# A DLRM tower kernel on eight cores: gathers paced by product jobs, three products at the head of each slot, eight of fourteen jobs split

## The chip, the cores and the metric

The program runs on all 8 cores of one Trainium2 chip. Each core takes 256 of the 2048 samples, and no core needs anything of another. The metric is device time in microseconds (us) of the slowest core.

## The reference

For each sample, 39 rows of 16 numbers are gathered from 39 tables (x, "features"). Two layers of a compressed interaction network follow, and then three small dense layers:

```python
e = stack([tbl_0[ids[:, 0]], ..., tbl_38[ids[:, 38]]], axis=1)      # (2048, 39, 16)
def _cin_layer(h, h0, W, b):
    z = einsum('bhd,bmd->bhmd', h, h0).reshape(b, h*m, d)
    return relu(einsum('oc,bcd->bod', W, z) + b)
y0 = _cin_layer(e, e, W0, b0)                  # 39*39 products into 128 outputs
hidden, direct0 = y0[:, :64], y0[:, 64:]
direct1 = _cin_layer(hidden, e, W1, b1)        # 64*39 products into 128 outputs
z = sum(concat([direct0, direct1]), axis=-1)   # over the 16 numbers of an embedding
h = relu(concat([z, dense_ctx]) @ W_top1 + b_top1)
h = relu(h @ W_top2 + b_top2); y = h @ W_top3
```

All of it is float32.

## The kernel before, in words

**Tiles and slots.** A core's samples go in 9 tiles: 16, seven times 32, and 16 samples. A tile's matmuls have 16 columns a sample, so 512 columns (256 in tiles 0 and 8). The work is written as slots t = 0 to 8. Slot t does layer 1 of tile t (ten jobs p0 to p9) and layer 0 of tile t + 1 (four jobs q0 to q3), and prepares x of tile t + 2 (job x0). `ORDER` is the order of the 15 jobs in a slot; slot 0 has its own, `ORDER_FIRST`. `ZJ` lists all p and q jobs in order, tile 0's q jobs ahead of slot 0 (`HEAD`). Every engine walks the same order.

**A job.** A q job: TensorE's `broadcast` (L697) makes sums of two features in PSUM (bb), ScalarE's `squares` (L503, L506) squares them into z. A p job: VectorE's `product` (L604) multiplies xm (features, repeated over partitions, loaded by DMA) with y2 (the hidden outputs of layer 0, spread over partitions by TensorE's `spread`, L706) into z. Both: TensorE's `weigh` multiplies z with weights and adds into y0p (q jobs) or y1p (p jobs). Each of these two is one PSUM tensor, used for one tile after another. `weigh` of ("p", 0) of a tile waits on s_r1, until `layer1_out` (L524) of ScalarE has read the tile before out of y1p; `weigh` of ("q", 0) does the same with `layer0_out` (L517, L518). A job has two chunks of 128 rows, but q3 has one.

**Whole and split.** A whole job's weighing is a float32 matmul for each chunk (L725; the trace holds two records for each). A split job's z is parted in a high half zh and a low half zl, and three fast matmuls for each chunk (L735, L736, L742) take the place of the float32 one. The high half is a pass of ScalarE (L506 for squares, L569 for products), the low half a subtraction on VectorE or GpSimd (L359; `has_low`, `on_pool`). VectorE makes the low half of the job two places back in `ZJ` (`LOW_LAG`). Slots 0 and 1 split q3 alone, slots 2 to 7 split q1, q3, p3, p5, p7 and p9, with the low halves of p3 and p7 on GpSimd. q3 is weighed as one matmul of parts that lie in its spare rows (L732; L356 on VectorE).

**TensorE's order.** At the place i of `ZJ` it issues a spread if i is 2 or 5 places after the slot's first job (`Y_SPREAD_AT`), then the broadcast of job i if that is a q job, and then weighs all jobs up to i - 5 (`LAG`; 3 in slot 0). z has 9 buffers (`NZ`), so a product can be at most 9 jobs ahead of the weighing. zh and zl have 6 (`NS`), bb has 2 (`NB`).

**ScalarE's and VectorE's side lists.** ScalarE runs `layer1_out` of tile t - 1 after the job of index 5 in slot t (`Y1_AT`), `layer0_out` of tile t + 1 at index 12 (`Y0_AT`), and `x_high` at the place of x0, index 9. VectorE runs `x_low` at index 12 (GpSimd does it for tiles 6 to 8), `y_low` and `sum_direct0` at 13, and `sum_direct1` at 7.

**How features arrive.** GpSimd's `gather` (L443) is an indirect DMA of 128 rows into xg; a tile needs 10 (5 in tiles 0 and 8). Tiles 0 to 2 are gathered at once, and tile t + 3 during slot t, one or two gathers after each of products p0 to p7. SyncE then issues: `store` (L392, xg to DRAM, after all gathers of the tile), `fetch` (L398, DRAM to xf), and `load` (L408, DRAM to xm, four DMAs of 640 KB, each partition group reading the same rows). Tiles 0 and 1 (`TURNED`) take another way to xf: `turn` (L382), one small DMA for each gather. From xf, `x_high` and `x_low` (L490, L365) make xt, on which the broadcasts work. The order on SyncE's queue is store(u), fetch(u), load(u - 1); after the load in round u = 3 come the weights of the top layers, 1 MB.

## Time and profile before

| | us |
|---|---|
| median of 3 runs | 251.35 (249.18 to 253.56) |
| the profiled execution | 249.67 |
| its span, first to last instruction, slowest core (core 2) | 247.9 |
| spans of the eight cores | 239.6 to 247.9 |
| TensorE busy, of the span | 211.0 (85%) |
| VectorE | 156.4 (63%) |
| GpSimd | 121.0 (49%) |
| ScalarE | 96.5 (39%) |

Times in the rows are microseconds from a core's first instruction. A row of the timeline reads: start, duration, engine, line, operation, what it writes <- what it reads, the shape, how many such instructions in a row, and in brackets the idle time of the engine ahead of it and what ended that. PE is TensorE, DVE VectorE, ACT ScalarE, POOL GpSimd, SPq the queue of SyncE. "remote" stands where the trace doesn't name what ended a wait. Where a matmul follows a float32 one, its recorded duration holds the end of the other's work too.

### The profile page before, as it was taken

The page shows a single profiled execution, that of the slowest core. Times are in us where ns is not written, and L with a number is a line of the kernel's source. Part 1 is how long each engine was busy: PE and PEld are TensorE (multiplying, and loading weights), DVE is VectorE, ACT ScalarE, POOL GpSimd, SP SyncE. Part 2 cuts the span into 40 slices and gives each one's busy share as a digit, 9 for nine tenths or more (in the row PEclk, how much of TensorE's full clock was granted, in tenths as well). Part 3 has the DMA queues.
Part 4 walks back from the last instruction along what each step waited for, and adds up shares of the span by engine and source line. Part 5 has one row for each costly group of instructions (what it writes and reads, how often), then busy time and mean ns, then how long its engine had stood idle before and what let it go on. Part 6 is the DMA issues. An engine that isn't in the chain of part 4 may idle for free.

```text
span 247.9 us, 2161 instructions; the slowest of 8 cores (239.6 to 247.9 us)
## 1 busy us (share of the span) xinstructions
PE 211.0 (85%) x720; PEld 132.6 (54%) x720; DVE 156.4 (63%) x168; ACT 96.5 (39%) x134; POOL 121.0 (49%) x103
## 2 busy tenths in 40 slices
PE   0228116569999999999999999999999999998996
PEld 0217105336744545566466646655665566566985
DVE  2133207034795398789967886886698669957802
ACT  2127021052522425345635635364535344424612
POOL 3778775504385067817883888478004301603300
PEclk9999755759999999999999999999999999999999
DMA  6484746671389958953694589289859995000000
GB/s 126 115 230 102 132 89 115 108 169 18 45 118 189 262 55 117 209 101 51 147 207 67 61 199 189 39 73 195 159 57 109 198 186 96 3 0 0 0 0 4
DMA packets 29546, 26.89 MB, mean 108 GB/s; under 512 B 15292, under 2 KB 19444, under 8 KB 29534
## 3 DMA queue, kind: packets, MB, share of 16 engines
q1 hardware_dynamic: 26542, 24.64, 54.6%
q0 software_dynamic: 2560, 0.66, 3.8%
q10 hardware_dynamic: 432, 1.45, 1.8%
q8 instruction: 6, 0.10, 0.2%
q14 instruction: 6, 0.05, 0.1%
HBM read 25.96 MB, written 0.66 MB: 107 GB/s over the span
## 4 chain that ended last, share of the span: by engine, by line
PE 75%; another core or an unknown queue 9%; ACT 4%; DVE 4%; DMA 3%; issue 2%; POOL 1%; SPq 1%; ACTq 0%
PE y1p L725 32%; PE y0p L725 12%; PE y1p L742 5%; PE y1p L735 5%; PE y1p L736 5%; PE bb L697 5%; DMA qb<-in_qb 3%; DVE z L604 2%; ACT z L503 2%; PE y L706 1%; PE y0p L763 1%; PE bb L777 1%; ACT ph L541 1%; PE y0p L735 1%
## 5 line engine op out<-in xcount | busy, mean ns | idle before, releaser
L443 POOL DMA_INDIRECT xg<-in_table,idx x80 | 83.2, 1040 | 60.7 <-DVE z L604 41.9
L604 DVE TENSOR_TENSOR z<-xm,y 128x1024 f32<-128x1024 f32 (+1 forms) x90 | 95.7, 1098 | 15.3 <-PE y L706 11.1
L725 PE MATMUL y1p<-z,w1s 128*128 128x512 f32 (+1 forms) x232 | 98.5, 557 | 0.7 <-ACT r L524 0.7
L725 PEld LDWEIGHTS y1p<-z,w1s 128*128 128x128 f32 x232 | 44.9, 195 | 35.6 <-issue 30.4
L359 POOL TENSOR_TENSOR zl<-z,zh 128x1024 fp32r<-128x1024 f32 (+1 forms) x15 | 33.0, 2200 | 45.8 <-ACT zh L569 45.5
L503 ACT ACTIVATE z<-bb 128x1024 f32<-128x1024 f32 (+2 forms) x35 | 28.5, 838 | 51.0 <-PE bb L697 37.1
L569 ACT ACTIVATE zh<-z 128x1024 fp32r<-128x1024 f32 (+1 forms) x32 | 30.3, 951 | 35.1 <-DVE z L604 35.1
L697 PE MATMUL bb<-xt,sel 103*128 103x512 f32 (+1 forms) x61 | 29.3, 558 | 13.7 <-DVE xt L365 8.4
L725 PE MATMUL y0p<-z,qw 128*128 128x512 f32 (+1 forms) x84 | 38.1, 589 | 0.0
L359 DVE TENSOR_TENSOR zl<-z,zh 128x1024 fp32r<-128x1024 f32 (+1 forms) x23 | 26.0, 1132 | 6.2 <-ACT zh L569 6.2
L725 PEld LDWEIGHTS y0p<-z,qw 128*128 128x128 f32 x84 | 18.0, 216 | 15.1 <-issue 12.6
L697 PEld LDWEIGHTS bb<-xt,sel 103*128 103x128 f32 x61 | 12.6, 215 | 24.0 <-issue 17.2
L735 PE MATMUL y1p<-zh,ph 128*128 128x512 f32 (+1 forms) x64 | 24.5, 389 | 0.0
L611 DVE TENSOR_TENSOR yhl<-r,yhl 64x512 fp32r<-64x512 f32 (+1 forms) x9 | 9.0, 999 | 24.1 <-ACT r L518 19.0
L736 PE MATMUL y1p<-zh,pl 128*128 128x512 f32 (+1 forms) x64 | 23.1, 366 | 0.0
L706 PE MATMUL y<-yhl,sel 128*128 128x512 f32 (+1 forms) x18 | 10.3, 582 | 9.8 <-issue 9.8
L517 ACT ACTIVATE yhl<-y0p,bias 64x512 fp32r<-64x512 f32 (+1 forms) x9 | 5.7, 636 | 33.0 <-PE y0p L732 16.1
L742 PE MATMUL y1p<-zl,ph 128*128 128x512 f32 (+1 forms) x64 | 18.4, 369 | 0.0
L356 DVE TENSOR_TENSOR zh<-z,zh 32x512 fp32r<-32x512 f32 (+1 forms) x9 | 5.6, 624 | 17.4 <-ACT zh L506 14.2
L735 PEld LDWEIGHTS y1p<-zh,ph 128*128 128x128 f32 x64 | 12.0, 188 | 5.2 <-issue 3.3
L736 PEld LDWEIGHTS y1p<-zh,pl 128*128 128x128 f32 x64 | 12.1, 189 | 2.4 <-issue 0.5
L742 PEld LDWEIGHTS y1p<-zl,ph 128*128 128x128 f32 x64 | 11.5, 188 | 2.1
(63 smaller groups left out, 127.7 us busy)
## 6 DMA issues: line engine op xcount, KB each, us to landing
xm<-feature_rows SPq DMA_DIRECT2D x24, 640.0 KB, 15.7
xm<-feature_rows SPq DMA_DIRECT2D x8, 256.0 KB
xm<-feature_rows SPq DMA_DIRECT2D x4, 384.0 KB
xg<-in_table,idx POOLq DMA_INDIRECT x80
w1s<-in_w ACTq DMA_DIRECT2D x2, 640.0 KB
xm<-feature_rows SPq DMA_DIRECT2D x4, 320.0 KB, 6.7
feature_rows<-xg SPq DMA_DIRECT2D x7, 80.0 KB
t1s<-in_t SPq DMA_DIRECT2D x1, 512.0 KB
```

The source lines that it names most:

```text
L359: engine.tensor_tensor(zl[to], z[at], zh[to].bitcast(F32), ALU.subtract).then_inc(s_lo, 1)
L443: pool.indirect_dma_start(xg[:, k, :], None, table, bass.IndirectOffsetOnAxis(idx[:, k:k + 1], 0))\
L503: last = act.activation(z[at], added, ACT.Square)
L569: act.activation(zh[split_used((t, job))], z[used((t, job))], ACT.Copy).then_inc(s_hi, 1)
L604: dve.tensor_tensor(z[at], xm[:, t % 2, 2 * j:2 * j + 2, c], y2[:, v, c].unsqueeze(1).to_broadcast([P, 2, cols(t)]), ALU.mult).then_inc(s_ ...
L611: dve.tensor_tensor(yhl[direct, c], r0[hidden, c], yhl[hidden, c].bitcast(F32), ALU.subtract)\
L697: mm = pe.matmul(sums(t, job)[:, j, 0:cols(u)], sel[0:KX, c * P:(c + 1) * P], xt[:, u % NX, 0:cols(u)], start=True, stop=True)
L706: pe.matmul(y2[:, v, 0:cols(u)], sel[:, (NQ + v) * P:(NQ + v + 1) * P], yhl[:, 0:cols(u)], start=True, stop=True).then_inc(s_y2, 1)
L725: mm = pe.matmul(y[:, c0], (qw if job[0] == "q" else w1s)[r, c, :], z[r, k, k0, c0], start=(c == 0), stop=(job[0] == "p" and c == NP1 - 1))
L735: pe.matmul(y[:, c0], wh[r, c, :], zh[r, ks, k0, c0], start=(c == 0), stop=False)
L736: pe.matmul(y[:, c0], wl[r, c, :], zh[r, ks, k0, c0], start=False, stop=False)
L742: mm = pe.matmul(y[:, c0], wh[r, c, :], zl[r, ks, k0, c0], start=False, stop=(job[0] == "p" and c == NP1 - 1))
```

## The change

- The order of a slot becomes p0, p1, p2, q0, q1, p3, q2, p4, q3, p5, p6, p7, p8, p9, x0, in slot 0 as well.
- In slots 2 to 7 the split jobs are q0, q1, q2, q3, p3, p5, p6 and p8, with the low halves of p3, p6 and p8 on GpSimd. Slots 0, 1 and 8 split what they did.
- Two tiles are gathered at once in place of three. The rest of the gathers form one list of which slot 0 takes 10 and each slot after it 12, spread over products p0 to p9 (p0 to p7 in slot 0). So tile 2 is gathered in slot 0, tile 3 and two gathers of tile 4 in slot 1, and the list ends in slot 5.
- Tile 1 is stored and fetched like the later ones; `turn` is left for tile 0. xm of tile 1 comes in one part.
- SyncE's order is store(u), fetch(u), load(u); the weights of the top layers follow load(3).
- `x_high` and `x_low` stand at the end of the slot (index 14), all `x_low` on VectorE, x_low(1) after the third product of slot 0. `layer0_out` stands at index 13; `layer1_out` keeps index 5, `Y_SPREAD_AT` its 2 and 5.

```diff
--- before.py
+++ after.py
@@ -57,28 +57,25 @@
-ORDER = [("q", 0), ("q", 1), ("p", 0), ("p", 1), ("q", 2), ("p", 2), ("q", 3), ("p", 3), ("p", 4),
-         ("x", 0), ("p", 5), ("p", 6), ("p", 7), ("p", 8), ("p", 9)]
-AHEAD = [("p", 0), ("p", 1), ("p", 2)]
-ORDER_FIRST = AHEAD + [job for job in ORDER if job not in AHEAD]
+ORDER = [("p", 0), ("p", 1), ("p", 2), ("q", 0), ("q", 1), ("p", 3), ("q", 2), ("p", 4), ("q", 3),
+         ("p", 5), ("p", 6), ("p", 7), ("p", 8), ("p", 9), ("x", 0)]
 LAST_Q = ("q", NQ // 2)
...
 LAST_P = ("p", NPJ - 1)
-GATHER_AHEAD = 3
-GATHERS_AT = (0, 0, 1, 1, 2, 3, 4, 5, 6, 7)
+FIRST_GATHERED = 2
+GATHERS_PER_SLOT = (10,) + (12,) * (NT - 1)
+GATHERS_AT = {10: (0, 0, 1, 2, 3, 4, 4, 5, 6, 7), 12: (0, 1, 2, 2, 3, 4, 5, 5, 6, 7, 8, 9)}
 POOL_FROM = 2
-POOL_LOW = POOL_LATE = [("p", 3), ("p", 7)]
+POOL_LOW = [("p", 3), ("p", 6), ("p", 8)]
 POOL_LAST = [("p", 1), ("p", 4), ("p", 7)]
-X_POOL = 6
 WHOLE_HEAD = [("q", 0), ("q", 1), ("q", 2)]
 WHOLE_EARLY = [job for job in ORDER if job != LAST_Q]
-WHOLE = WHOLE_LATE = [("q", 0), ("q", 2), ("p", 0), ("p", 1), ("p", 2), ("p", 4), ("p", 6), ("p", 8)]
+WHOLE = [("p", 0), ("p", 1), ("p", 2), ("p", 4), ("p", 7), ("p", 9)]
 WHOLE_LAST = [("p", 0), ("p", 2)]
@@ -87,15 +84,15 @@
 NX = 3
-TURNED = 2
+TURNED = 1
 W1_HALVES = (slice(0, NP1 // 2), slice(NP1 // 2, NP1))
-TURN_AT = (4,)
 Y_LOW_AT = 13
...
 TOP_LOAD_AT = 3
-Y0_AT = ORDER.index(LAST_Q) + LAG + 1
+Y0_AT = ORDER.index(LAST_Q) + LAG
 Y1_AT = 5
-X_LOW_AT = ORDER.index(("x", 0)) + 3
+X_LOW_AT = ORDER.index(("x", 0))
+X_SECOND_AT = 2
@@ -117,12 +114,8 @@
     return [NQ - 1] if job == LAST_Q else [2 * n, 2 * n + 1]
-def order(t):
-    return ORDER_FIRST if t == 0 else ORDER
 def load_parts(u):
-    return ((0, 2), (2, NG1)) if u == 0 else ((0, 4), (4, NG1)) if u == 1 else ((0, NG1),)
+    return ((0, 2), (2, NG1)) if u == 0 else ((0, NG1),)
 def parts(job):
@@ -137,7 +130,7 @@
-ZJ = [(t, job) for t in range(-1, NT) for job in order(t) if job[0] != "x" and tile_of(t, job) is not None]
+ZJ = [(t, job) for t in range(-1, NT) for job in ORDER if job[0] != "x" and tile_of(t, job) is not None]
 HEAD = [tj for tj in ZJ if tj[0] < 0]
@@ -151,16 +144,16 @@
     return out
-def by_slot(t, early, first, late, last):
-    return early if t < POOL_FROM else first if t < NT - GATHER_AHEAD else late if t < NT - 1 else last
+def by_slot(t, early, middle, last):
+    return early if t < POOL_FROM else middle if t < NT - 1 else last
 def whole(t, job):
-    return job in (WHOLE_HEAD if t < 0 else by_slot(t, WHOLE_EARLY, WHOLE, WHOLE_LATE, WHOLE_LAST))
+    return job in (WHOLE_HEAD if t < 0 else by_slot(t, WHOLE_EARLY, WHOLE, WHOLE_LAST))
 def on_pool(t, job):
-    return job in by_slot(t, [], POOL_LOW, POOL_LATE, POOL_LAST) and not whole(t, job)
+    return job in by_slot(t, [], POOL_LOW, POOL_LAST) and not whole(t, job)
 def has_low(t, job):
@@ -394,34 +387,30 @@
             def fetch(u):
-                sp.wait_ge(s_xt, u - 1)
+                if u >= 2:
+                    sp.wait_ge(s_xt, u - 1)
                 sp.dma_start(xf[:, u % 2, 0:cols(u)], rows(u).rearrange("(f s) d -> f (s d)", f=FPAD)[0:F, :])\
                   .then_inc(s_xf[u % 2], 16)
-            def load(u, chosen=(0, 1)):
+            def load(u):
                 if u >= 2:
...
                 for part, (g0, g1) in enumerate(load_parts(u)):
-                    for m in range(XG) if part in chosen else ():
+                    for m in range(XG):
                         one = rows(u).rearrange("(g m s) d -> m g (s d)", g=NG1, m=XG)[m:m + 1, g0:g1, :]
...
             store(0)
-            turn(1, range(TURN_AT[0]))
             sp.wait_ge(s_store[0], 16)
             load(0)
-            turn(1, range(TURN_AT[0], NG[1]))
-            store(1)
-            sp.wait_ge(s_store[1], 16)
-            load(1, (0,))
-            for u in range(2, NT):
+            for u in range(1, NT):
                 store(u)
...
                 fetch(u)
-                load(u - 1, (1,) if u == 2 else (0, 1))
+                load(u)
                 if u == TOP_LOAD_AT:
@@ -430,7 +419,6 @@
                     sp.dma_start(bt2s[:, :], bt2_d).then_inc(s_top, 16)
-            load(NT - 1)
             for part, columns in enumerate((slice(0, EARLY), slice(EARLY, B))):
@@ -448,27 +436,23 @@
             pool.wait_ge(s_index, 1)
-            for u in range(GATHER_AHEAD):
+            for u in range(FIRST_GATHERED):
                 for g in range(NG[u]):
                     gather(u, g)
-            done = 0
+            paced = [(u, g) for u in range(FIRST_GATHERED, NT) for g in range(NG[u])]
             for t in range(NT):
-                for n, job in enumerate(order(t)):
-                    if job[0] == "p" and t + GATHER_AHEAD < NT and job[1] in GATHERS_AT:
+                now = paced[:GATHERS_PER_SLOT[t]]
+                paced = paced[GATHERS_PER_SLOT[t]:]
+                for n, job in enumerate(ORDER):
+                    if job[0] == "p" and now:
                         pool.wait_ge(s_prod, N_PROD[t, job])
-                        for g in range(NG[t + GATHER_AHEAD]):
-                            if GATHERS_AT[g] == job[1]:
-                                gather(t + GATHER_AHEAD, g)
-                    if n == X_LOW_AT and X_POOL <= t + 2 < NT:
-                        pool.wait_ge(s_lo_p, done)
-                        x_low(pool, t + 2)
-                        pool.wait_ge(s_xt, t + 3)
+                        for ug, at in zip(now, GATHERS_AT[GATHERS_PER_SLOT[t]]):
+                            if at == job[1]:
+                                gather(*ug)
                     if tile_of(t, job) is not None and on_pool(t, job):
                         split_low(pool, t, job, s_lo_p)
-                        done = N_LO_P[t, job]
             for u in range(TURNED):
@@ -559,7 +543,7 @@
             for t in range(NT):
-                for n, job in enumerate(order(t)):
+                for n, job in enumerate(ORDER):
                     u = tile_of(t, job)
@@ -647,20 +631,20 @@
             for t in range(NT):
-                for n, job in enumerate(order(t)):
+                for n, job in enumerate(ORDER):
                     if job[0] != "x" and tile_of(t, job) is not None:
...
                             product(t, job)
-                        if t == n == 0:
+                        if t == 0 and n == X_SECOND_AT:
                             x_low(dve, 1)
...
                             split_low(dve, *ZJ[i], s_lo_v)
-                    if n == X_LOW_AT and t + 2 < min(NT, X_POOL):
-                        x_low(dve, t + 2)
                     if n == Y_LOW_AT and t + 1 < NT:
                         y_low(t + 1)
+                    if n == X_LOW_AT and t + 2 < NT:
+                        x_low(dve, t + 2)
                     if n == Y1_AT + 2 and t >= 1:
@@ -789,7 +773,7 @@
                 if i < len(ZJ):
-                    t, n = ZJ[i][0], order(ZJ[i][0]).index(ZJ[i][1])
+                    t, n = ZJ[i][0], ORDER.index(ZJ[i][1])
                     for v in range(NV):
```

## Rows read from the trace of the kernel before

**Rows 1.** The page: TensorE's busy tenths in 40 slices of the span, core 2.

```profile
PE   0228116569999999999999999999999999998996
```

**Rows 2.** Spans and granted clocks of the cores.

```profile
core 1: 246.0 us, clock 0.962
...
core 6: 245.3 us, clock 0.963
```

**Rows 3.** Timeline of ScalarE, core 2: evictions of y1p.

```profile
114.84 0.69 ACT L524 ACTIVATE r<-y1p,bias 128x512 f32<-128x512 f32 x1 [0.37 <-PE y1p L742]
137.90 0.69 ACT L524 ACTIVATE r<-y1p,bias 128x512 f32<-128x512 f32 x1 [0.37 <-PE y1p L742]
```

**Rows 4.** Timeline of core 2 in slots 2 and 3: a split job, ScalarE's passes.

```profile
105.85 0.40 PE L735 MATMUL y1p<-zh,ph 128*128 128x512 f32 x1
...
107.25 0.63 PE L697 MATMUL bb<-xt,sel 103*128 103x512 f32 x2
...
108.68 1.06 ACT L569 ACTIVATE zh<-z 128x1024 fp32r<-128x1024 f32 x1 [4.96 <-DVE z L604]
...
109.64 1.92 ACT L503 ACTIVATE z<-bb 128x1024 f32<-128x1024 f32 x2
```

**Rows 5.** The chain that ended last (start, us, what), core 2: two whole jobs.

```profile
118.38 3.43 PE y1p L725 x8
```

**Rows 6.** Timeline of core 2 at the start of tile 8's product jobs.

```profile
225.74 0.69 ACT L524 ACTIVATE r<-y1p,bias 128x512 f32<-128x512 f32 x1 [2.47 <-PE y1p L742]
...
226.48 1.13 PE L725 MATMUL y1p<-z,w1s 128*128 128x256 f32 x4 [0.66 <-ACT r L524]
```

**Rows 7.** Timeline of core 2: a spread and the products behind it.

```profile
85.34 0.80 PE L706 MATMUL y<-yhl,sel 128*128 128x512 f32 x1
...
86.27 2.35 DVE L604 TENSOR_TENSOR z<-xm,y 128x1024 f32<-128x1024 f32 x2 [4.21 <-PE y L706]
```

**Rows 8.** Groups of GpSimd by form, core 2: busy us, mean ns, idle before.

```profile
L443 POOL DMA_INDIRECT xg<-in_table,idx x80 | 83.2, 1040 | 60.7 <-DVE z L604 41.9 <-issue 18.2 <-ACT zh L569 0.3
L359 POOL TENSOR_TENSOR zl<-z,zh 128x1024 fp32r<-128x1024 f32 x12 | 28.6, 2383 | 34.9 <-ACT zh L569 34.7
```

**Rows 9.** Timeline of core 4 at the start.

```profile
32.09 0.63 ACT L490 ACTIVATE xt<-xf 39x512 fp32r<-39x512 f32 x1 [5.69 <-DMA xf<-xg]
...
33.58 1.19 PE L697 MATMUL bb<-xt,sel 103*128 103x512 f32 x2 [5.57 <-DVE xt L365]
...
39.19 0.59 PE L697 MATMUL bb<-xt,sel 103*128 103x512 f32 x1
41.57 0.38 SPq L392 DMA_DIRECT2D feature_rows<-xg  x1
...
46.40 0.63 ACT L490 ACTIVATE xt<-xf 39x512 fp32r<-39x512 f32 x1 [5.51 <-DMA xf<-feature_rows]
...
48.26 1.28 PE L697 MATMUL bb<-xt,sel 103*128 103x512 f32 x4
```

**Rows 10.** Timeline of core 1 at the start.

```profile
41.65 0.47 ACT L517 ACTIVATE yhl<-y0p,bias 64x256 fp32r<-64x256 f32 x1 [14.94 <-remote]
...
45.22 1.19 PE L697 MATMUL bb<-xt,sel 103*128 103x512 f32 x2 [1.45 <-DVE xt L365]
...
60.49 1.29 PE L697 MATMUL bb<-xt,sel 103*128 103x512 f32 x4
```

**Rows 11.** Timeline of core 2: the last gather of tile 3 and its store.

```profile
57.97 0.95 POOL L443 DMA_INDIRECT xg<-in_table,idx  x1 [0.30 <-issue]
60.35 0.38 SPq L392 DMA_DIRECT2D feature_rows<-xg  x1
```

**Rows 12.** Timeline of core 6 in slot 2: two evictions and the products between.

```profile
80.66 0.69 ACT L524 ACTIVATE r<-y1p,bias 128x512 f32<-128x512 f32 x1 [0.70 <-PE y1p L725]
...
84.48 2.35 DVE L604 TENSOR_TENSOR z<-xm,y 128x1024 f32<-128x1024 f32 x2 [13.54 <-DMA xm<-feature_rows]
...
111.29 0.69 ACT L524 ACTIVATE r<-y1p,bias 128x512 f32<-128x512 f32 x1 [0.37 <-PE y1p L742]
```

## The prediction

> **What bounds the kernel now.** I read the slices of the page first: TensorE is at 9 in nearly every slice from the tenth to the end [rows 1], so from about 56 us on it works without a pause, and only what it is given to do, or a new wait in its own queue, moves the end there. Next the spans of the cores: the page shows core 2, the slowest; cores 1 and 6 end 1.9 and 2.6 us before it [rows 2]. Then the evictions of y1p, one to a slot: 23.06 us lie between two of them [rows 3]. That is the length of a slot. TensorE fills it, so its matmuls are the price list. A split job of 512 columns is six matmuls, 105.85 to 107.25: 1.40 us [rows 4]. A whole one is four records: eight follow each other in 3.43 us, so 1.72 us [rows 5]. Splitting saves TensorE 0.31 us a job, and it costs ScalarE a second pass and VectorE or GpSimd a subtraction.
>
> **What is removed and added in a slot.** In slots 2 to 7, eight of fourteen jobs are split in place of six, which is q0 and q2 more. TensorE: 2 x 0.31 = 0.6 us less. If nothing else happened, a slot would take 22.45 us and six slots 3.5 us less (slot 7 weighs squares of the last, narrow tile, so a little less than that).
>
> **The order has a price that stands in no instruction.** All product jobs of a tile add into the one tensor y1p, and weigh(t, p0) waits until layer1_out has read the previous tile out of it. Before, q0 and q1 are weighed between (t-1, p9) and (t, p0), over 3 us of work that covers the eviction. Now p0 comes straight after p9, with only spread(t, 1) between. The trace has this case once: slot 8 has product jobs alone, and there ScalarE evicts tile 7 from 225.74 on, and TensorE goes on at 226.48 after 0.66 us of idle [rows 6]. That is the least a slot can now pay, in slots 1 to 7.
>
> It pays more where ScalarE is not at that place. layer1_out stands in ScalarE's list after the job of index 5. That was p2, a whole job, for which ScalarE does nothing; it is now p3, a split one, and behind q0 and q1, both split. I count from the start of spread(t, 0), with TensorE's own order (it weighs five jobs behind):
> - TensorE: spread 0.24; weigh p7, whole, to 1.96; broadcast q0 0.47 to 2.43; p8, split, to 3.85; broadcast q1 to 4.32; p9, whole, to 6.04; spread(t, 1) to 6.28. It could begin p0 at 6.28.
> - VectorE: the first product starts 0.9 us after the spread [rows 7], three more follow at 1.17 us each (two take 2.35) [rows 12]; p3 is done at about 5.6.
> - ScalarE: a pass over a 1024-wide tile takes 0.96 us in a row of two, 1.06 for the high part of a product [rows 4]. q0 needs two passes, 2.63 to 4.5; q1 two, 4.5 to 6.4; p3's high part to 7.4; then the eviction, 0.69 us [rows 3], to 8.1.
> So TensorE waits from 6.28 to 8.1, 1.8 us, in each of slots 2 to 6. Net of the 0.6 saved: +1.2 us a slot, +6.0 over five. Slot 1 splits nothing new and ScalarE is early: +0.7. In slot 7 the squares are half as wide, about 0.5 us a pass, so q0 and q1 take 2 us less; p3, its high part and the eviction give 6.9 against 5.8, a wait of 1.1, less 0.3 saved: +0.8. Slot 8 is as before. Sum of the slots: **+7.5 us**.
>
> **What stays covered.** GpSimd has 12 gathers in slots 1 to 4 (10 before) and three subtractions in place of two (x_low goes back to VectorE). With 1.04 us of work and the 0.30 between them, and 2.38 us a subtraction [rows 8], that is 16.1 + 7.1 = 23.2 us. In my slot of 24.3 us this fits; in one of 22.45 it would not, and would set the slot at 23.2. VectorE has ten products, four subtractions at about 1.2 and the small ones: near 21 us. Both are closer to the bound than before, but their results are due late: the low part of q2, the last that VectorE makes of the new ones, is ready some 4 us before TensorE asks for it. GpSimd's low part of p8 is done 2 us ahead.
>
> The subtraction of GpSimd runs beside VectorE's work at 2.38 us, with none of the twelve far from it [rows 8]. The Trainium skill (GPSIMD Engine Reference, Specifications) says that GpSimd's paths to SBUF are shared with VectorE and contend with its instructions that read two SBUF inputs; VectorE's added subtractions are of that kind. If GpSimd's three grew by half, that rule would make its slot 26.8 us in slots 2 to 4, about 7 us in all; by the row, which has such overlap in it already, nothing. The row gives 0, the rule an upper end.
>
> **The start.** Tile 1 is stored and fetched in place of ten small copies, and tile 2 isn't gathered ahead. The first is a small gain. Core 4's x_high(1) starts at 32.09 and its broadcast(0, q0) at 33.58 [rows 9], after ten copies that go out one by one; a store and a fetch take 4.83 us up to x_high (41.57 to 46.40, same rows) from the landing of the last gather, which both ways wait for. The gain lies between nothing and 2 us; an estimate of 1.7 puts the broadcast at 31.9, with three products ahead of it. The second costs. Tile 2's last gather waits for product p7 of slot 0, and x(2) must be there before broadcast(1, q0), or TensorE's queue stands. VectorE reaches p7 behind the subtraction of q3, which follows q3's broadcast. Before, that broadcast came 5.6 us after q0's (33.58 to 39.19) with p0 to p2 weighed between; now q0 and q1 are weighed between too, 3.6 us at the 1.8 of that stretch. So on core 4: q0 at 31.9, q3 at 41.1, ScalarE's two passes and the subtraction to 43.2, p7 done at 43.9. From there: gather to store 2.4 us [rows 11], store to x_high 4.8, high and low to the broadcast 1.9: 53.1, where it was 48.26 [rows 9]. p7 has been weighed and the spread made by then (1.1 us that were still to do before), so 3.8 to 4.0 us late. On core 1, where ScalarE starts tile 0 only at 41.65 and broadcast(0, q0) comes at 45.22 and broadcast(1, q0) at 60.49 [rows 10], VectorE makes three products before x_low(1) in place of one (+1.2), and the same steps from 46.4 end near 68.1: 7.6 less 1.1, 6.5 late. I take the middle of the two, **+5.2 us**; the bounds are 4.0 and 6.5.
>
> One thing comes back, on some cores: core 6 has 30.63 us between its evictions at 80.66 and 111.29, with products waiting 13.54 us for xm of tile 2, which shares the queues with the top layers' 1 MB [rows 12]. That load now goes out a slot before it is needed and the top layers' behind the next: 7.6 us back there, none on cores 0 to 3. Core 6: 245.3 + 4.0 + 7.5 - 7.6 = 249.2. Core 1: 246.0 + 5.2 + 7.5 = 258.7. The slowest core sets the time, and 249.67 is 1.8 above its span of 247.9, so 260.5 us. The profiled execution is 1.7 below the median of 251.35, inside the spread of the three runs, and I leave that.
>
> **Rivals.**
> - *The wait at the start vanishes (not slower).* Cores 0 to 3 lose time before 56 us because ScalarE's first eviction comes late, on core 1 by 14.94 us for a reason the trace can't name, and core 4 doesn't [rows 9, 10]. If that comes from the traffic of gathers and small copies at 24 to 40 us, which the change thins, all cores go as core 6: 249.2 + 1.8 = 251. For it: the stretch is full of transfers. Against: cores 4 to 7 have the same transfers and no such wait. It decides if the first eviction of y0p starts before 30 us on all cores.
> - *The eviction costs only 0.7 us a slot.* If ScalarE were at layer1_out in time, slots 1 to 7 give 7 x 0.7 - 3.5 = +1.4, and the time is 254.4. Against it stands the list order.
> - *Another engine or a transfer binds as well.* The fetch of tile 3 or 4 sits behind xm and the top layers' 1 MB, and a few microseconds are lost again in slot 2 or 3, as on core 6; or GpSimd grows as above: 264 to 268.
> - *Faster.* Only with the first rival and a start that loses nothing: 251 - 4 = 247 or below.
>
> **How the numbers follow.** Forecast 0.62; start waits vanish 0.18; eviction at 0.7 us 0.07; another binds 0.09; faster 0.04. A measurement of this kernel tells about 2% from no change, 5 us. Slower by over 2% is above 256.4: the forecast but for its lowest ends, and the worse case: 0.68. Within 2%: the two cases at 251 and 254 and what falls out of the others: 0.27. Faster: 0.05. The range goes from the 251 of the first rival to 265, where both start-up bound and a late fetch would add up.
>
> **What would show it.** In the profile after: TensorE idle before y1p L725 put down to the eviction of r, about 1.8 us in each of slots 2 to 6 and 0.7 in slot 1, 11 us in all; 24.2 to 24.4 us between evictions of y1p; ScalarE's eviction directly behind p3's high part. At the start a wait of TensorE's bb matmul for x_low of tile 2, 4 us or more, behind a gather released by product p7. No product waiting for xm in slot 2. I am wrong if slots take 23 us or less (then ScalarE isn't late, or the count of TensorE's work is off), if GpSimd's low parts are what TensorE waits for, or if the first eviction of y0p is early on every core.

## The result, and the profile after

The changed kernel takes 280.95 us (278.78 to 289.05, four runs) against 250.26 us (249.13 to 253.56) of the kernel before: a ratio of 1.118 (95%: 1.104 to 1.133), slower. Medians here are of all runs, while the ratios, and the gains against the changed kernel given below, are of the runs in which neither die was slowed by a lower granted clock: 278.78 and 280.12 us for the changed kernel, so that a gain is known to 1 or 2 us. The direction was the forecast one, the size was not: 260.5 us, and at most 265. The profiled execution took 280.12 us.

The cores of the changed kernel:

```profile
core 0: 278.3 us, clock 0.944
core 1: 266.6 us, clock 0.951
...
core 4: 275.4 us, clock 0.942
...
core 6: 266.7 us, clock 0.952
```

Core 2 was the slowest at 247.9; now it is core 0. The page of the changed kernel (core 0), TensorE in 40 slices, then four groups (busy, mean ns | idle before):

```profile
PE   0408009935999779687997799679897977999996
...
L709 PE MATMUL y1p<-z,w1s 128*128 128x512 f32 (+1 forms) x232 | 103.6, 578 | 10.5 <-ACT r L508 10.5
...
L681 PE MATMUL bb<-xt,sel 103*128 103x512 f32 (+1 forms) x61 | 31.6, 596 | 29.3 <-DVE xt L358 22.0
...
L595 DVE TENSOR_TENSOR yhl<-r,yhl 64x512 fp32r<-64x512 f32 (+1 forms) x9 | 18.3, 2028 | 14.2 <-ACT r L502 14.2
...
L690 PE MATMUL y<-yhl,sel 128*128 128x512 f32 (+1 forms) x18 | 10.7, 605 | 11.7 <-DVE yhl L595 11.7
```

(L709 was L725, L681 was L697, L690 was L706, L595 was L611, L508 was L524.) The row of nines [rows 1] is broken up. TensorE idles 10.5 us for the eviction, which was forecast (11). It idles 22.0 us for x_low, 19.5 of them before the first eviction of y1p and 2.4 in the two slots after it. And it idles 11.7 us for y_low (L595), which no step named; y_low itself has grown to a mean of 2028 ns, from 999 before.

How long is a slot? Evictions of y1p, core 1 of the changed kernel, ScalarE's timeline, to be read as [rows 3]:

```profile
89.21 0.69 ACT L508 ACTIVATE r<-y1p,bias 128x512 f32<-128x512 f32 x1
...
115.92 0.69 ACT L508 ACTIVATE r<-y1p,bias 128x512 f32<-128x512 f32 x1
...
142.63 0.69 ACT L508 ACTIVATE r<-y1p,bias 128x512 f32<-128x512 f32 x1
...
171.05 0.69 ACT L508 ACTIVATE r<-y1p,bias 128x512 f32<-128x512 f32 x1
```

26.7, 26.7 and 28.4 us, where 24.3 were forecast and 23.06 stood before. The same three slots by windows (length; busy us of PE, PEld, DVE, ACT, POOL; then the granted clock, the DMA share, GB/s):

```profile
89.20:115.90 26.70, 22.99 (x76) 14.20 (x76) 21.79 (x20) 13.17 (x17) 19.37 (x15) 1.00 0.79 141
115.90:142.60 26.70, 22.99 (x76) 14.20 (x76) 22.30 (x20) 13.06 (x17) 19.69 (x16) 1.00 0.75 127
142.60:171.00 28.40, 24.72 (x76) 14.78 (x76) 22.98 (x20) 13.06 (x17) 21.11 (x17) 0.94 0.66 113
```

TensorE is busy 22.99 of 26.70 us. The other 3.71 are two idles. Both are visible in core 0's timeline (from one eviction of y1p to the next, this is the fourth slot, 156.78 to 183.55):

```profile
172.55 3.58 DVE L595 TENSOR_TENSOR yhl<-r,yhl 64x512 fp32r<-64x512 f32 x1 [1.71 <-ACT r L502]
...
173.20 2.37 POOL L352 TENSOR_TENSOR zl<-z,zh 128x1024 fp32r<-128x1024 f32 x1
...
176.18 0.51 PE L690 MATMUL y<-yhl,sel 128*128 128x512 f32 x1 [2.15 <-DVE yhl L595]
...
182.60 1.06 ACT L553 ACTIVATE zh<-z 128x1024 fp32r<-128x1024 f32 x1
...
183.55 0.69 ACT L508 ACTIVATE r<-y1p,bias 128x512 f32<-128x512 f32 x1
...
184.29 1.98 PE L709 MATMUL y1p<-z,w1s 128*128 128x512 f32 x4 [1.60 <-ACT r L508]
```

*The eviction*: it begins as p3's high half (182.60) ends, and TensorE stands 1.60 us. A slot of 26.71 us less the forecast 22.45 of work and the 3.71 of idle leaves 0.55, so each idle costs about a quarter of a microsecond more than its length (below: its refill). The wait costs 1.85 us: the forecast 1.8, at its place.

*The spread*: it stands 2.15 us for y_low, VectorE's subtraction over 64 x 512, usually 0.69 us and here 3.58. GpSimd's low part of p8 (2.37 us) ends at 175.57, y_low 0.56 later. The next slot (core 0):

```profile
199.45 2.38 POOL L352 TENSOR_TENSOR zl<-z,zh 128x1024 fp32r<-128x1024 f32 x1 [3.48 <-DVE z L588]
...
200.46 1.92 DVE L595 TENSOR_TENSOR yhl<-r,yhl 64x512 fp32r<-64x512 f32 x1 [1.14 <-ACT r L502]
```

GpSimd ends at 201.83, y_low at 202.38, again 0.55 later, and the spread waits 1.6. The length that y_low has beyond GpSimd's end is the same on all cores (0.28 us for the half-wide last tile), so it isn't slowed; it makes no headway until that subtraction is over. It goes the other way too, here on core 0, where the first row holds two subtractions and GpSimd's takes 2.92 us:

```profile
208.37 2.35 DVE L352 TENSOR_TENSOR zl<-z,zh 128x1024 fp32r<-128x1024 f32 x2
...
210.03 2.92 POOL L352 TENSOR_TENSOR zl<-z,zh 128x1024 fp32r<-128x1024 f32 x1 [8.20 <-ACT zh L553]
```

The kernel before has it as well, so its trace could have told. On core 2 three of nine y_low are held (2.92, 0.80 and 1.42 us), the longest of them here:

```profile
103.76 2.92 DVE L611 TENSOR_TENSOR yhl<-r,yhl 64x512 fp32r<-64x512 f32 x1 [1.37 <-ACT r L518]
```

GpSimd's subtraction runs there from 103.76 to 106.13, and y_low ends 0.55 later; no one waited for it: TensorE took the spread at 109.04, 2.4 us after that, without an idle.

At the start, core 0 of the changed kernel:

```profile
34.51 0.32 SPq L392 DMA_DIRECT2D xf<-feature_rows  x1
34.88 4.79 SPq L402 DMA_DIRECT2D xm<-feature_rows  x4
39.62 0.63 ACT L474 ACTIVATE xt<-xf 39x512 fp32r<-39x512 f32 x1 [11.81 <-DMA xf<-feature_rows]
...
41.12 1.19 PE L681 MATMUL bb<-xt,sel 103*128 103x512 f32 x2 [12.22 <-DVE xt L358]
...
64.25 0.63 ACT L474 ACTIVATE xt<-xf 39x512 fp32r<-39x512 f32 x1 [7.95 <-DMA xf<-feature_rows]
...
65.75 1.19 PE L681 MATMUL bb<-xt,sel 103*128 103x512 f32 x2 [7.31 <-DVE xt L358]
```

x(1) starts at 39.62 here, and at 33.1 to 37.0 on the other cores; I had put it at 30.4 (x_high) and the broadcast at 31.9. x(2) is late behind p7 as forecast: 7.31 us here, 5.17 on core 1, and 4.7 to 8.5 over all cores.

**Where 30 us went.** Core 0 after against core 2 before, by the nine evictions of y1p: 3.45 up to the first, then 3.5, 4.95, 7.0, 3.3, 3.2, 3.05, 1.4 and 0 in slots 1 to 8; 29.85 in all of the 30.4 between the spans.

### The profile page after: what moved, and what is told of

Its sections match the earlier page's. It is cut to its first block, busy times and chain, and to the rows that moved or that the text cites. A ratio compares the mean times of both kernels' runs of the same rounds, so it can differ in the third digit from the quotient of the medians.

```text
span 278.3 us, 2209 instructions; the slowest of 8 cores (266.6 to 278.3 us)
## 1 busy us (share of the span) xinstructions
PE 214.4 (77%) x744; PEld 136.6 (49%) x744; DVE 176.1 (63%) x177; ACT 106.2 (38%) x146; POOL 129.9 (47%) x106
## 4 chain that ended last, share of the span: by engine, by line
PE 42%; DMA 19%; DVE 14%; issue 9%; ACT 9%; POOL 6%; ACTq 0%
PE y1p L709 22%; DMA xg<-in_table,idx 8%; POOL xg L431 6%; DMA xf<-feature_rows 5%; DVE z L588 5%; PE bb L681 5%; DVE yhl L595 5%; DMA feature_rows<-xg 4%; ACT zh L490 3%; DVE zl L352 2%; ACT r L508 2%; PE y1p L719 2%; PE y1p L726 2%; PE y1p L720 2%; PE y0p L720 1%
## 5 line engine op out<-in xcount | busy, mean ns | idle before, releaser
L709 PE MATMUL y1p<-z,w1s 128*128 128x512 f32 (+1 forms) x232 | 103.6, 578 | 10.5 <-ACT r L508 10.5
L352 POOL TENSOR_TENSOR zl<-z,zh 128x1024 fp32r<-128x1024 f32 (+1 forms) x21 | 48.4, 2303 | 45.6 <-ACT zh L553 41.9
L709 PEld LDWEIGHTS y1p<-z,w1s 128*128 128x128 f32 x232 | 45.7, 201 | 48.2 <-issue 28.9
L681 PE MATMUL bb<-xt,sel 103*128 103x512 f32 (+1 forms) x61 | 31.6, 596 | 29.3 <-DVE xt L358 22.0
L352 DVE TENSOR_TENSOR zl<-z,zh 128x1024 fp32r<-128x1024 f32 (+1 forms) x29 | 35.2, 1232 | 18.2 <-ACT zh L490 17.5
L553 ACT ACTIVATE zh<-z 128x1024 fp32r<-128x1024 f32 (+1 forms) x32 | 29.6, 951 | 27.8 <-DVE z L588 27.8
L681 PEld LDWEIGHTS bb<-xt,sel 103*128 103x128 f32 x61 | 13.1, 227 | 41.7 <-issue 40.8
L595 DVE TENSOR_TENSOR yhl<-r,yhl 64x512 fp32r<-64x512 f32 (+1 forms) x9 | 18.3, 2028 | 14.2 <-ACT r L502 14.2
L719 PE MATMUL y1p<-zh,ph 128*128 128x512 f32 (+1 forms) x64 | 24.2, 384 | 0.0
L720 PE MATMUL y1p<-zh,pl 128*128 128x512 f32 (+1 forms) x64 | 23.1, 367 | 0.0
L490 ACT ACTIVATE zh<-bb 128x1024 fp32r<-128x1024 f32 (+2 forms) x27 | 22.0, 815 | 0.0
L358 DVE TENSOR_TENSOR xt<-xf,xt 39x512 fp32r<-39x512 f32 (+1 forms) x9 | 5.6, 626 | 24.0 <-ACT xt L474 23.9
L690 PE MATMUL y<-yhl,sel 128*128 128x512 f32 (+1 forms) x18 | 10.7, 605 | 11.7 <-DVE yhl L595 11.7
L474 ACT ACTIVATE xt<-xf 39x512 fp32r<-39x512 f32 (+1 forms) x9 | 5.2, 578 | 34.2 <-DMA xf<-feature_rows 29.2
L709 PE MATMUL y0p<-z,qw 128*128 128x512 f32 (+1 forms) x36 | 15.1, 567 | 0.0
L720 PE MATMUL y0p<-zh,ql 128*128 128x512 f32 (+1 forms) x36 | 13.5, 377 | 0.0
L719 PE MATMUL y0p<-zh,qh 128*128 128x512 f32 (+1 forms) x36 | 13.4, 377 | 0.0
```

The costliest lines, as they stand in the source:

```text
L352: engine.tensor_tensor(zl[to], z[at], zh[to].bitcast(F32), ALU.subtract).then_inc(s_lo, 1)
L490: last = act.activation(zh[split_used((t, job))], added, ACT.Square)
L553: act.activation(zh[split_used((t, job))], z[used((t, job))], ACT.Copy).then_inc(s_hi, 1)
L595: dve.tensor_tensor(yhl[direct, c], r0[hidden, c], yhl[hidden, c].bitcast(F32), ALU.subtract)\
L681: mm = pe.matmul(sums(t, job)[:, j, 0:cols(u)], sel[0:KX, c * P:(c + 1) * P], xt[:, u % NX, 0:cols(u)], start=True, stop=True)
L709: mm = pe.matmul(y[:, c0], (qw if job[0] == "q" else w1s)[r, c, :], z[r, k, k0, c0], start=(c == 0), stop=(job[0] == "p" and c == NP1 - 1))
```

## The experiments

**Each suspect amended alone, in the changed kernel.** The theory: eviction wait 1.85 us a slot, y_low's hold up to 2.35, the late x(2), each on the path. The rival: one of them only hides another. First, the subtraction of p8 goes back to VectorE (p7 is whole, so two remain on GpSimd).

```
-POOL_LOW = [("p", 3), ("p", 6), ("p", 8)]
+POOL_LOW = [("p", 3), ("p", 6)]
```

> Kernel after, but GpSimd makes the low halves of p3 and p6 alone in slots 2 to 7; that of p8 goes to VectorE. Theory A (VectorE's y_low is held while GpSimd's subtraction of p8 runs beside it, and TensorE's spread waits for y_low): y_low falls from 3.6 us to 0.7, TensorE's idle before the spread (2.1, 2.1, 2.1, 1.6, 1.5 and 0.4 us in slots 3 to 8) goes, about 10 us in all; the extra subtraction of 1.2 us on VectorE stands ahead of p3 and makes the eviction up to 1 us a slot later. Net 4 to 10 us shorter than the kernel after, 271 to 277 us. Theory B (y_low is late because the engines ahead of it are late, the overlap is chance): y_low's wait stays and the time is that of the kernel after, or longer by some us, since VectorE has more to do.

275.14 us; ratio to the kernel before 1.100 (1.088 to 1.112). Every y_low is back at 0.69, and a slot at full clock is 24.6 (core 1, 149.03 to 173.67), the forecast 24.3 and a little. The wait of the eviction is 1.9 us there, as VectorE's added subtraction makes it later. But the gain is 5.7 us, less than the hold's sum: the slots before and behind it have a granted clock of 0.94 and last 26.3.

```
-Y1_AT = 5
+Y1_AT = 4
```

> Kernel after with layer1_out one place earlier in ScalarE's list, behind the squares of q1 and ahead of the high half of p3. Theory A (ScalarE reaches the eviction late because q0, q1 and p3 take five passes first): TensorE's idle ahead of y1p's first matmul falls from 1.6 us to about 0.7 in each of slots 2 to 7, 0.9 to 1.0 us a slot, 5 to 6 us in all: 275 to 276 us. Theory B (the wait is the eviction itself, and ScalarE is in time): nothing changes. Theory C (what is gained here is lost at the wait for y_low, which comes later in the same slot): the idle moves there and the time stays within 1 us.

272.48 us against 250.91, and 7.7 us gained where 5 to 6 were expected. Core 1, its timeline, the two waits of a slot:

```profile
87.75 1.98 PE L709 MATMUL y1p<-z,w1s 128*128 128x512 f32 x4 [0.65 <-ACT r L508]
...
106.38 0.50 PE L690 MATMUL y<-yhl,sel 128*128 128x512 f32 x1 [2.11 <-DVE yhl L595]
```

Ahead of p3's high half the eviction costs 0.65, as in [rows 6]; y_low's wait stands unchanged. So the two are separate, and my count of ScalarE's list was right: its last pass is what made 0.65 into 1.6.

```
-FIRST_GATHERED = 2
+FIRST_GATHERED = 3
```

> Kernel after with tile 2 gathered at the start as well (three tiles ahead, and every later gather a tile earlier). Theory A (the start is long because tile 2's last gather waits for product p7 of slot 0): TensorE's wait for x_low of tile 2 (4.7 to 8.5 us on the eight cores) goes, and so do those of tile 3 (0.9 to 1.9 us); 6 to 8 us less: 273 to 275 us. Theory B (the start is set by tile 1's way through DRAM and the transfers there are in the way of each other): ten more gathers in the first 37 us change the wait for x_low of tile 1 (up to 12 us) for the worse, and less than 3 us come back.

269.71 us against 250.91, and 9.8 us gained where 6 to 8 were expected. The wait for x_low of tile 2 is 0.2 us on cores 0 to 3, 1.2 on core 4 and 2.6 to 5.5 on the others. The edit does more than amend the start: the gathers end a slot earlier, GpSimd's subtraction of p8 in slot 4 begins sooner, y_low is held for 1.4 us in all and TensorE doesn't wait for it, so that this slot takes 24.5 us in place of 26.7. In exchange ScalarE's late first eviction, gone from all cores of the changed kernel (26.4 to 27.8), is back on cores 0 to 3 (32.5 to 41.6), here core 2:

```profile
38.71 0.47 ACT L501 ACTIVATE yhl<-y0p,bias 64x256 fp32r<-64x256 f32 x1 [12.44 <-remote]
```

All three together:

> Kernel after with the three single edits together: layer1_out one place earlier, p8's low half on VectorE, three tiles ahead. If the three causes are separate, their gains of 8.5, 5.8 and 11.2 us add up: 255 us. If the waits cover each other or each removed wait uncovers the next (VectorE's added subtraction ahead of p3, the stall of ScalarE's start on cores 0 to 3), 258 to 264 us.

257.78 us; 1.023 (1.011 to 1.035). Singly the three gave 5.7 + 7.7 + 9.8 = 23.2 us, together 22.4 (the expectation took the differences of the medians of all runs). Core 3:

```profile
118.75 0.69 ACT L508 ACTIVATE r<-y1p,bias 128x512 f32<-128x512 f32 x1
...
142.13 0.69 ACT L508 ACTIVATE r<-y1p,bias 128x512 f32<-128x512 f32 x1
```

A slot of 23.4 us: 22.45 of work and 0.65 of idle with its refill. Even amended, the order's 0.9 is more than the 0.6 that the splits save. Slots 5 and 6, where TensorE also idles 0.3 us for y_low, take 24.5 and 23.9 us, against 23.1 and 22.4 before. So this form doesn't beat the kernel before.

**The hold by itself.** GpSimd keeps its three subtractions and every other instruction; p8's waits until y_low is done.

```
 if tile_of(t, job) is not None and on_pool(t, job):
+    if job == ("p", 8) and t + 1 < NT:
+        pool.wait_ge(s_ylo, t + 2)
     split_low(pool, t, job, s_lo_p)
```

> Kernel after; GpSimd waits with the subtraction of p8 until VectorE's y_low is done, no work is moved or left out. Theory A (the subtraction holds y_low while it runs): y_low takes 0.7 us in place of 1.8 to 3.6, TensorE's wait for it goes (2.35, 2.35, 2.35, 1.85, 1.7 us a slot with the refill of the pipe), about 11 us in all, 268 to 271 us. Its limit: the low half of p8 is ready about 2.4 us after the spread and due at 3.4. Theory B (y_low is slow for another reason, or what is gained is lost at the eviction): 277 us or more.

Core 1, y_low and two evictions:

```profile
129.92 0.69 DVE L597 TENSOR_TENSOR yhl<-r,yhl 64x512 fp32r<-64x512 f32 x1 [1.71 <-ACT r L504]
```

```profile
114.17 0.67 ACT L510 ACTIVATE r<-y1p,bias 128x512 f32<-128x512 f32 x1
139.24 0.67 ACT L510 ACTIVATE r<-y1p,bias 128x512 f32<-128x512 f32 x1
```

Same engines, same work, only the overlap taken away: 0.69 in place of 3.54, no wait of the spread, and a slot of 25.07 in place of 26.7. That settles the mechanism, and core 1's span falls from 266.6 to 258.4 us. The gather that runs beside y_low here (129.57 to 130.51) does not hold it. Which of two near starts wins isn't settled: in the changed kernel y_low's record begins 0.65 us before GpSimd's, and it is held all the same. The slowest core gained much less than expected: 276.16 us, 1.106 (1.093 to 1.118), 3.1 us gained. GpSimd's work now slips and holds the next of VectorE's, x_low (GpSimd's subtraction ends at 133.05):

```profile
131.35 2.24 DVE L358 TENSOR_TENSOR xt<-xf,xt 39x512 fp32r<-39x512 f32 x1
```

A wait for x_low of 0.4 us appears in slots 2 to 4 and of 0.6 to 1.0 in the next two, and the slowest core loses at the start: core 0 has 30.6 and 28.6 us in slots 1 and 2, with x_low(3) and x_low(4) 2.42 and 3.29 late and a granted clock of 0.94. With Y1_AT = 4 on top:

> The run before it with layer1_out one place earlier too. If the two waits are all that a slot pays, slots take 22.45 us and 0.9 for the eviction, 23.4 us, in slots 2 to 6 (26.7 in the kernel after), and the clock stays at full speed: 258 to 262 us, all of the rest of the way to 250 being the start. If slots take 24 us or more, something else is late.

267.47 us, 1.070 (1.063 to 1.078); slots 24.2 (core 1, 113.46 to 137.62), not 23.4: the waits for x_low remain.

**The parts in the kernel before.** Only the two more splits:

```
-WHOLE = WHOLE_LATE = [("q", 0), ("q", 2), ("p", 0), ("p", 1), ("p", 2), ("p", 4), ("p", 6), ("p", 8)]
+WHOLE = WHOLE_LATE = [("p", 0), ("p", 1), ("p", 2), ("p", 4), ("p", 6), ("p", 8)]
```

> Kernel before with q0 and q2 split as well in slots 2 to 7, both low halves on VectorE; order, gathers and start as before. Theory A (splitting itself pays 0.3 us a job on TensorE, and in the old order ScalarE and VectorE have room): 3.3 us less than the kernel before, 247 us. Theory B (VectorE, which then has over 21 us of work in a slot of 22.4, or ScalarE's longer list ahead of the eviction, gives it back): 250 us or more, with TensorE idle before matmuls of low halves or of y1p.

255.65 us; 1.016 (1.010 to 1.023). The expected gain of 3.3 us isn't there; the time is 1.6% longer, less than the 2% that I take as told apart. Core 1's timeline:

```profile
151.09 1.26 POOL L365 TENSOR_TENSOR xt<-xf,xt 39x512 fp32r<-39x512 f32 x1
...
152.43 2.37 POOL L359 TENSOR_TENSOR zl<-z,zh 128x1024 fp32r<-128x1024 f32 x1
...
152.49 1.19 PE L697 MATMUL bb<-xt,sel 103*128 103x512 f32 x2 [3.06 <-POOL xt L365]
```

TensorE outruns x_low on GpSimd; core 1's slot 4 is 27.2 us (136.71 to 163.95), while its slot 3 is the 22.45 that the splits promise (114.26 to 136.71). With x_low on VectorE throughout (X_POOL = NT):

> Kernel before with eight of fourteen jobs split, as in the earlier run of it (255.65 us), but with all x_low on VectorE. Theory A (what splitting more costs in the old order is x_low of tiles 6 to 8, which stands behind late gathers and subtractions on GpSimd; TensorE waited 4.6 us for it): 3 to 5 us less than that run, 250 to 252 us. Theory B (VectorE is full with one more small operation and four subtractions): the same or more, with waits for low halves or y_low.

254.11 us against 252.17: still no gain. On core 0 TensorE waits 0.7 us a slot for GpSimd's low parts of p. The 0.6 us a slot are real on TensorE, and other engines' due times eat them.

Only the new order, six jobs split (the order list, X_POOL = NT, Y0_AT one less, X_LOW_AT at x):

> Kernel before with the new order of jobs alone (x_high and x_low at its end as in the kernel after); six jobs split, gathers and start as before. Theory A (the order is the root: y1p's next use stands right behind its last, and y_low stands close ahead of the spread): TensorE waits for the eviction in each slot, 1.6 us in slots 2 to 6 and 0.7 in slots 1 and 7, and at times for y_low; 11 to 16 us longer than before, 261 to 267 us. Theory B (the order costs only with the heavier splitting, GpSimd's third low half above all): 255 us or less.

271.92 us; 1.084 (1.068 to 1.100), far over the expectation. No y_low is held here, the eviction wait is 1.9, yet most of core 1's slots are 26.9. Core 1, windows of 1.4 us from the idle on, and TensorE's instruction behind it:

```profile
119.69 2.78 PE L725 MATMUL y1p<-z,w1s 128*128 128x512 f32 x4 [1.91 <-ACT r L524]
```

```profile
120.40:121.80 1.40, 1.40 (x4) 0.60 (x3) 0.70 (x2) 0.00 (x0) 1.32 (x2) 0.62 1.03 190
121.80:123.20 1.40, 1.40 (x4) 0.75 (x3) 0.69 (x1) 0.00 (x0) 1.40 (x1) 0.50 0.99 221
123.20:124.60 1.40, 1.40 (x4) 0.65 (x3) 0.53 (x1) 1.02 (x1) 1.24 (x2) 0.66 1.01 202
```

Behind the idle the granted clock falls to 0.50, the lower level of 1.2 GHz, and then it is 1.00 again. It costs 1.7 us: 26.9 is 23.06 + 2.15 + 1.7. Of the 48 idles of the eviction in slots 2 to 7 of the eight cores, some 30 are followed by such a fall. The changed kernel has it one to three times on each core in slots 1 to 4 (core 1's slot of 28.4, again 1.7 above 26.7), 14 times in all: 12 of them come within about 1 us behind the idle of 2.1 us for y_low, which stands 24 times, one behind an eviction's 1.68 and none behind the 38 evictions' 1.60. So the hold costs more than its own length; what decides between the idles that are followed by a fall and those that are not the rows don't show.

Only the order and the place of x undone in the changed kernel, three tiles gathered ahead:

> Kernel after with the old order of jobs (and x_high, x_low at their old places), and with three tiles gathered at the start, since x of tile 2 is due earlier in the old order. Eight jobs split, three low halves on GpSimd, gathers of 12 to a slot and tile 1 through DRAM stay. Theory A (the order is the root): no wait for the eviction, none for y_low; against the kernel after with three tiles ahead (269.7 us) some 13 to 17 us less, 253 to 257 us. Theory B (GpSimd's 23 us of work to a slot, or y_low held by its subtraction, costs in any order): TensorE waits for low halves or for y_low, 260 us or more.

298.96 us; 1.194 (1.185 to 1.202): my theory of 253 to 257 fell. Core 4's timeline:

```profile
129.99 0.83 SPq L385 DMA_DIRECT2D feature_rows<-xg  x1
...
145.25 0.32 SPq L392 DMA_DIRECT2D xf<-feature_rows  x1
...
147.27 0.63 ACT L474 ACTIVATE xt<-xf 39x512 fp32r<-39x512 f32 x1 [9.30 <-DMA xf<-feature_rows]
...
153.00 1.19 PE L681 MATMUL bb<-xt,sel 103*128 103x512 f32 x2 [5.78 <-DVE xt L358]
```

The store goes out behind xm's 2.56 MB on SyncE's queue, and the fetch, which waits for it, follows 15 us later. So the change's transfers need the time that x at the slot's end gives them. The same lesson from the other side, two tiles ahead in the kernel before (GATHER_AHEAD = 2), for which I expected 250 to 257:

> Kernel before with two tiles gathered at the start in place of three, and nothing else. Theory A (ScalarE's late first eviction of y0p on cores 0 to 3 comes with the gathers of tile 2 in the first 37 us): that eviction starts before 30 us on all eight cores, where it was at 29 to 42 on four. The price is the wait for x of tile 2, 5 us or more at the end of slot 0 on every core. Time 250 to 257 us. Theory B (the late eviction has another reason, and two tiles ahead in the kernel after lacked it for the order or for the shorter copies): it stays on cores 0 to 3, and the time is 256 us or more.

344.13 us; 1.371 (1.357 to 1.384). The first evictions are early on all cores, but x_low is missing in every slot, as on core 0:

```profile
123.20 1.19 PE L697 MATMUL bb<-xt,sel 103*128 103x512 f32 x2 [10.82 <-DVE xt L365]
```

**The start.** Does ScalarE's late eviction come from the third tile's gathers? In the kernel before I let them wait for product p0:

```
 for u in range(GATHER_AHEAD):
+    if u == 2:
+        pool.wait_ge(s_prod, N_PROD[0, ("p", 0)])
     for g in range(NG[u]):
```

> Kernel before with the gathers of tile 2 held at the start until the first product of slot 0 is made (28 us on core 4), nothing else. Theory A (ScalarE's first eviction of y0p is late on cores 0 to 3 because ten more gathers run while it waits): it starts before 30 us on all cores, slot 0 begins there about 10 us earlier, and since cores 4 to 7 then set the time (spans of 240 to 245), 245 to 249 us. Theory B (the order and the number of gathers don't matter, the late eviction comes and goes): it stays late on some of cores 0 to 3, and the time is 250 us or more.

252.5 us; 1.009 (1.005 to 1.013). All first evictions now start by 28.1. But the wait comes back in slot 0 on cores 0 to 3: at the second eviction of y0p on cores 0 and 3, at the squares of q3 just ahead of it on cores 1 and 2 (9.89 and 8.10 us, "remote" again). They evict tile 0's y1p at 65 to 67 as ever. Core 3, its last gather in the unbroken row of them and the second eviction of y0p:

```profile
53.00 0.94 POOL L443 DMA_INDIRECT xg<-in_table,idx  x1 [0.27 <-issue]
```

```profile
58.82 0.68 ACT L519 ACTIVATE yhl<-y0p,bias 64x512 fp32r<-64x512 f32 x1 [10.24 <-remote]
```

So the wait goes with gathers in a long row; why, the trace doesn't show. Two more on that kernel, the top layers' weights a slot later (TOP_LOAD_AT = 4), and both edits together:

> Kernel before with the 1 MB of weights of the top layers issued a round later, after load(3). Theory A (products of tile 2 wait up to 13.5 us on cores 4 to 7 because this traffic runs beside load(2)): that wait goes on cores 4 to 7 (5 to 7.5 us less there) and cores 0 to 3, which set the time, gain nothing: 250 to 251 us, with cores 4 to 7 at 235 to 240. Theory B (the wait is load(2)'s own length): nothing changes anywhere.

> Kernel before with both single edits: tile 2's gathers held until the first product, the top weights a round later. If the two waits at the start are separate and each sets one half of the chip, all eight cores end near 236 to 243: 241 to 246 us, 2 to 4% less than the kernel before. If holding the gathers only moves the wait to x of tile 2, 248 us or more.

253.17 us, 1.001 (0.990 to 1.012), and 252.06 us, 1.007 (1.000 to 1.014): nothing gained. With the weights later alone, products of tile 2 still wait 8.8 to 10.9 us for xm on cores 4 to 7 (11.2 to 13.5 before); their slot 2 is 1 to 6 us shorter, and their slot 4 is 5 to 7 us longer. And in the changed kernel tile 1 brought in by small copies, as before (TURNED = 2, the copies issued after load(0)):

> Kernel after with tile 1 turned by ten small copies again, in place of store and fetch; the rest of the order on SyncE as in the kernel after. Theory A (the start's wait for x_low of tile 1, up to 12 us on the slowest core, belongs to the way through DRAM beside xm of tile 0): x_high(1) moves from 33 to 40 us to about 32 on all cores, and the slowest core gains 3 to 7 us: 274 to 278 us. Theory B (the copies take as long): within 2 us of the kernel after.

282.67 us; 1.128 (1.115 to 1.142). x(1) starts at 32.65 to 35.9, a little earlier, but nothing is gained, and core 0 waits longer for x(2):

```profile
63.84 1.19 PE L683 MATMUL bb<-xt,sel 103*128 103x512 f32 x2 [11.23 <-DVE xt L358]
```

How tile 1 comes in isn't what costs the time. That tile 2 isn't gathered ahead is a cause (the run with three tiles), though that run keeps part of the waits on cores 5 to 7.

## Why the prediction missed

**The eviction step held.** Forecast 1.8 us in slots 2 to 6, 0.7 in slot 1, 1.1 in slot 7, 11 in all; core 0 has 1.6 of idle and the refill, 0.33 in slot 1, 1.42 in slot 7, and 10.5 in all. The run with the earlier eviction shows both its parts, the 0.65 that stays and ScalarE's list.

**The step that failed is "What stays covered".** It found GpSimd's and VectorE's totals to fit and GpSimd's low part of p8 to be 2 us ahead of TensorE. Both were true, and neither was the question. With x moved to the end and the spread due right behind p9, y_low had 0.8 us of lead (core 0, slot 4: it would have been done at 173.24, and TensorE came at 174.03), which I never worked out. And I asked only whether GpSimd's subtraction grows beside VectorE's. It does, from 2.37 to 2.6 and up to 3.1 us where VectorE's subtraction is already running, and TensorE never waits for that; what counts is VectorE's instruction, which stands still. On core 1 TensorE idled 2.1 us for y_low in each of slots 2 to 4, 1.62 and 1.46 in 5 and 6: 9.4 us, of which 0.7 in the last two stay in the run that only removes the overlap. The hold is 8.7 us, and 1.7 more for the fall of the clock behind one of its idles. Core 1's slots took 21.6 us more than core 2's before, 14.1 over the forecast 7.5; hold and fall are nearly three quarters of that.

The Trainium skill (SBUF — State Buffer, "SBUF: two separate sides") calls the port pair of VectorE and GpSimd an exclusive lock: whoever starts first, a VectorE instruction with two SBUF inputs or a GpSimd one, has it for its whole length. The traces agree in both directions: VectorE's y_low ends 0.55 us behind GpSimd's end, and GpSimd's subtraction takes 2.92 us when VectorE's runs into it. Only that the earlier start wins they don't bear out everywhere (slot 4 of core 0, above). I had read the rule in the Trainium skill (GPSIMD Engine Reference, Specifications) as a slowdown of GpSimd by half and priced it at nothing by GpSimd's row; a lock has to be priced at the instruction that comes second.

**The clock was left out.** 1.7 us, one to three times in slots 1 to 4 of each core, and longer stretches at the start. The idle was priced at its length alone. That the fall comes right behind an idle is seen in the changed kernel and in the run with the new order alone; no run holds the idles and takes the fall away.

**The start: right kind, wrong sizes.** "x(2) late behind p7" is there: 5.2 to 7.3 us on cores 1 and 0. Tile 1's term was missized: I gave store and fetch a gain of up to 2 us, and x(1) starts at 33.1 to 39.6 against 32.09 [rows 9] (32.1 to 33.7 on cores 4 to 7). On core 1 the first eviction of y1p came 2.3 us sooner than before (62.89 for 65.17), not 6.5 later, as its wait of 14.94 [rows 10] is gone; but cores 0 and 4 have it 7.9 and 15.6 later (70.63, 68.56). Core 0, which sets the time, had a span of 243.5 us before: its start grew by 7.9 us and its slots by 26.4. The forecast was added up on core 1, though core 2 was longer by 1.9 [rows 2 and the table]; by the same terms core 2 gives 262.4 us. And its 68.1 for core 1 is half a microsecond too much: 46.4 and the 21.2 of core 4's steps make 67.6. Neither slip explains the miss. And slots 1 to 4 of core 0 are 4.8 us longer together than core 1's: waits for x_low and a granted clock of 0.89 in slot 3.

**The rivals.** The first rival's condition, named also as a sign of being wrong, came true on every core, and the time didn't: what the late eviction gives back, late transfers and slots took. "Another engine binds as well" was the closest, at 264 to 268, with the wrong engine waiting. The long wait at xm of tile 2 is gone from every core, as forecast, but the top layers' weights were only a part of its reason: with them alone moved, cores 4 to 7 still lose 0.8 to 3.4 us in slot 2, where they lost 4.3 to 7.6. What stays open is why ScalarE's wait on cores 0 to 3 ends 3 to 17 us late while gathers follow each other; the profile says only "remote".

## What to carry to other kernels

For each result that a moved job needs, work out its lead over its user in the new order; an engine's total says nothing about it. Where GpSimd and VectorE both read two SBUF operands, put GpSimd's long one where no short, urgent one of VectorE falls. And an order, its queue of transfers and the number of tiles ahead belong together: this change without its order, and with a third tile ahead, took 299 us, more than the whole, so test an order with its transfers.

## What the runs showed that I had not expected

- A VectorE subtraction of 0.69 us took up to 3.58 us, and ended 0.55 us after GpSimd's, whose own length beside it stayed 2.37.
- After idles of 1.91 us the granted clock fell to 0.50 in most slots of one run, and in the changed kernel after half of the idles of 2.1 us and none of 1.60: 1.7 us each, nearly the idle again.
- A store of 80 KB queued behind 2.56 MB on one queue held up its fetch for 15 us.
- A wait of ScalarE that nothing in the trace explains moved with the row of gathers, from the first eviction of y0p to the second or the squares ahead of it, and only on cores 0 to 3.
